# Two indirect transfers under way: a wait ahead of each of GpSimd's scatters and gathers

## The chip, the cores and the metric

The kernel runs on one core of a Trainium2 chip. The metric is the device time of one execution in microseconds (us). Differences under about 0.3% (4 us here) can't be told from no change. The engines are TensorE (PE in the profile; PEld is its weight load), VectorE (DVE), ScalarE (ACT), GpSimd (POOL) and SyncE (SP, which mostly starts transfers).

## The reference

The input is x, 8 images of 128 channels and 32 x 32 points, which are read as 8 x 1024 tokens of 128 numbers. Three layers follow one another, each with its input added to its output:

```python
x = _L0_conv_ref(x, ...)                    # attention over 1024 tokens, 8 heads of 16, softmax
t = _to_tokens(x)
t = t + _L1_attn_ref(_ln_t(t), Wq, Wk, Wv)  # "spike" attention: thresholds and a causal mask
t = t + _L1_ffn_ref(_ln_t(t), Wr, br, W1, b1, W2, b2)
x = _from_tokens(t, x)
```

The last layer is the one that matters here. Each token is given to one of eight experts, the one with the largest routing probability, and that expert's two layers (128 to 512 to 128, with a gelu between) are applied to it:

```python
routes = jnp.argmax(route_prob, axis=-1)
...
    h = jax.nn.gelu(xt @ w1 + bb1, approximate=False)
    y = h @ w2 + bb2
    return (acc + y * (routes == e)[:, None].astype(y.dtype), None)
```

## The kernel before

The 8192 tokens are 64 tiles of 128 tokens. They are handled in two portions: images 0 to 5 (48 tiles) and images 6 and 7 (16 tiles). The program is a row of blocks, one after another: the first attention, then for each portion a spike block (`spike_kernel`, its block ends in L649) and a routing block (`routing_kernel`, L885), then one block for the experts (`expert_kernel`, L1057) and one for the result (`result_kernel`, L1258). All engines meet at the end of each block: none starts the next one before the last has finished. Within a block each engine has its own written order, and semaphores hold it where it needs another's work.

The expert layer is sorted. The routing block works out for each token its row in a table in memory in which the tokens of one expert stand together (`pos`), and each expert's rows fill whole tiles: 55 tiles (slots) for the first portion, 23 + 1 spare for the second. GpSimd then **scatters**: one indirect transfer takes a tile of the normalised tokens (`z_all`, 128 rows of 512 bytes) to its 128 rows of `rows_in` (function `scatter`, L1233, the transfer in L1236). SP loads the slots of `rows_in` one after another, the experts are applied, and SP stores each slot to `rows_out`. At last GpSimd **gathers**: one indirect transfer brings the 128 rows of one tile of tokens from `rows_out` back into `z_all` (function `gather`, L1240, the transfer in L1245).

The 64 scatters and 64 gathers stand in five rows, each on GpSimd, each with nothing of GpSimd's between its transfers:

- 28 scatters of the first portion beside the second portion's spike block (`send_first`, L1357),
- its other 20 beside the second portion's routing block (`send_rest`, L1362),
- the 16 scatters of the second portion at the start of the expert block (L1374),
- the 48 gathers of the first portion, later in the expert block, once SP has said (`s_early`, L1099) that all first stores have landed (L1377),
- the 16 gathers of the second portion in the result block (L1384).

Before the change no transfer of a row waits for another. All scatters of a portion count on one semaphore (`s_sent[h]`), and SP waits for all of them ahead of the first load (L1076) and ahead of the second portion's loads (L1094). The gathers of one image, eight tiles, count on one semaphore (`s_back[b]`).

In the result block VectorE adds to each tile of `t_all` its gathered expert output (L1268). For each it waits until all eight tiles of that image are back (L1267). TensorE turns four tiles at a time (L1278), ScalarE copies them (L1287) and SP stores them (L1293).

Of the kernel before, what the change touches and what calls it, by code (L numbers as in the profile page):

```python
# [12 lines left out]
B, C, N = 8, 128, 1024  # L13
# [5 lines left out]
KT = N // P  # L19
# [16 lines left out]
def portion(h):  # L36


    tiles = PORTIONS[h] * KT
    return PORTIONS[h], tiles, sum(PORTIONS[:h]) * KT, tiles + E - 1, h * SECOND  # L40
# [976 lines left out]
def expert_kernel(nc, sb, psum, sem, weights, s_ew, s_sent, s_early, ident, slot_expert, slot_start, rows_in, rows_out,  # L1017
# [39 lines left out]
    with nc.Block() as block:  # L1057
        @block.sync
        def _(sp):
            def row(s):  # L1060

                return s * P if isinstance(s, int) else sp.snap(s * P)

            def load(s, r, turned=None):
                first = row(s)
                if turned is not None:
                    sp.wait_ge(s_turn, turned)
                sp.dma_start(x_in[:, r, :], rows_in[bass.ds(first, P), :]).then_inc(s_x[r], 16)

            def store(s, r, h):  # L1070
                first = row(s - portion(h)[4])
                sp.wait_ge(s_y, s + 1)
                sp.dma_start(rows_out[h][bass.ds(first, P), :], y[:, r, :]).then_inc(s_st[r], 16)


            sp.wait_ge(s_sent[0], 16 * portion(0)[1])  # L1076
            for s in range(RING):
                load(s, s)

            for s in range(1, AHEAD):  # L1080
                load(s + 3, (s + 3) % RING, s)
                if s >= 3:
                    store(s - 3, (s - 3) % RING, 0)

            def round_of(i, h):
                for j in range(RING):
                    n = AHEAD + j
                    load(i * RING + (n + 3), (n + 3) % RING, i * RING + n)
                    store(i * RING + (n - 3), (n - 3) % RING, h)

            with sp.Fori(0, FETCH) as i:
                round_of(i, 0)

            sp.wait_ge(s_sent[1], 16 * portion(1)[1])  # L1094
            with sp.Fori(FETCH, TURNOVER) as i:
                round_of(i, 0)
            for r in range(RING):
                sp.wait_ge(s_st[r], 16 * len(range(r, SECOND, RING)))
            sp.sem_inc(s_early, 1)  # L1099
            with sp.Fori(TURNOVER, ROUNDS - 1) as i:  # L1100
                round_of(i, 1)
            for s in range(SLOTS - RING, SLOTS):
                if s + 3 <= SLOTS:
                    load(s + 3, (s + 3) % RING, s)
                store(s - 3, (s - 3) % RING, 1)
            for s in range(SLOTS - 3, SLOTS):
                store(s, s % RING, 1)

            for r in range(RING):
                sp.wait_ge(s_st[r], 16 * len(range(r, SLOTS, RING)))  # L1110
# [119 lines left out]
            result(s, s, 0, of[0])  # L1230


def scatter(pool, h, t, z_all, pos, rows_in, s_sent):  # L1233


    pool.indirect_dma_start(rows_in, bass.IndirectOffsetOnAxis(ap=pos[:, t:t + 1], axis=0),  # L1236
                            z_all[:, t, :], None).then_inc(s_sent[h], 16)


def gather(pool, h, z_all, pos_out, rows_out, s_sent, s_back):  # L1240

    _, HT, T0, _, _ = portion(h)
    pool.wait_ge(s_sent[h], 16 * HT)
    for t in range(T0, T0 + HT):
        pool.indirect_dma_start(z_all[:, t, :], None, rows_out[h],  # L1245
                                bass.IndirectOffsetOnAxis(ap=pos_out[:, t:t + 1], axis=0)).then_inc(s_back[t // KT], 16)


def result_kernel(nc, sb, psum, sem, z_all, t_all, gain, ident, out, s_back, gpsimd_too):

    RING = 4
    out_t = sb("out_t", [P, RING, HALF], F32)
    ps = [psum(f"ps_out{i}", [P, HALF], F32) for i in range(RING)]
    s_add = sem("o_add")
    s_ot = sem("o_turn")
    s_oc = sem("o_copy")
    s_out = [sem(f"o_out{i}") for i in range(RING)]
    with nc.Block() as block:  # L1258
        @block.gpsimd
        def _(pool):  # L1260
            gpsimd_too(pool)

        @block.vector
        def _(dve):
            for t in range(TILES):

                dve.wait_ge(s_back[t // KT], 16 * KT)  # L1267
                dve.scalar_tensor_tensor(out=t_all[:, t, :], in0=z_all[:, t, :], scalar=gain[:, t:t + 1],  # L1268
                                         in1=t_all[:, t, :], op0=ALU.mult, op1=ALU.add).then_inc(s_add, 1)

        @block.tensor
        def _(pe):
            for n in range(2 * B):
                pe.wait_ge(s_add, 4 * (n + 1))
                if n >= RING:
                    pe.wait_ge(s_oc, n - RING + 1)
                for q in range(4):
                    mm = pe.transpose(ps[n % RING][:, q * P:(q + 1) * P], t_all[:, 4 * n + q, :], ident[:, :])  # L1278
                mm.then_inc(s_ot, 1)

        @block.scalar
        def _(act):
            for n in range(2 * B):
                act.wait_ge(s_ot, n + 1)
                if n >= RING:
                    act.wait_ge(s_out[n % RING], 16 * (n // RING))
                act.activation(out_t[:, n % RING, :], ps[n % RING][:, :], ACT.Copy).then_inc(s_oc, 1)  # L1287

        @block.sync
        def _(sp):  # L1290
            for n in range(2 * B):
                sp.wait_ge(s_oc, n + 1)
                sp.dma_start(out[n // 2, :, n % 2 * HALF:(n % 2 + 1) * HALF],  # L1293
                             out_t[:, n % RING, :]).then_inc(s_out[n % RING], 16)
            for r in range(RING):
                sp.wait_ge(s_out[r], 16 * len(range(r, 2 * B, RING)))


def build(nc, x, w_proj, b_proj, w_out, b_out, wq, wk, wv, wr, br, w1, b1, w2, b2, out):
# [4 lines left out]
    def allocators(ctx, tag=""):  # L1304

        return (lambda n, s, d: ctx.enter_context(nc.sbuf_tensor(n + tag, s, d)),
                lambda n, s, d: ctx.enter_context(nc.psum_tensor(n + tag, s, d)),
                lambda n: ctx.enter_context(nc.semaphore(n + tag)))

    with ExitStack() as top:  # L1310
        sb, _, sem = allocators(top)
# [12 lines left out]
        z_all = sb("z_all", [P, TILES, C], F32)  # L1324
        pos = sb("pos", [P, TILES], U32)
        pos_out = sb("pos_out", [P, TILES], U32)
# [8 lines left out]
        s_clear = sem("e_clear")  # L1335
        s_zero = sem("e_zero")
        s_early = sem("e_early")
        s_sent = [sem(f"e_sent{h}") for h in range(2)]
        s_back = [sem(f"e_back{b}") for b in range(B)]

        def clear_and_load(sp):

# [14 lines left out]
        def send_first(pool):  # L1357
            pool.wait_ge(s_zero, 16)
            for t in range(sent_beside):
                scatter(pool, 0, t, z_all, pos, rows_in, s_sent)  # L1360

        def send_rest(pool):  # L1362
            for t in range(sent_beside, portion(0)[1]):
                scatter(pool, 0, t, z_all, pos, rows_in, s_sent)
# [8 lines left out]
        def send_second_fetch_first(pool):  # L1373
            for t in range(portion(0)[1], TILES):  # L1374
                scatter(pool, 1, t, z_all, pos, rows_in, s_sent)
            pool.wait_ge(s_early, 1)
            gather(pool, 0, z_all, pos_out, rows_out, s_sent, s_back)  # L1377
# [4 lines left out]
        with ExitStack() as ctx:  # L1382
            result_kernel(nc, *allocators(ctx), z_all, t_all, gain, ident, out, s_back,
                          lambda pool: gather(pool, 1, z_all, pos_out, rows_out, s_sent, s_back))  # L1384
# [24 lines left out]
```

## Time and profile before

| | us |
|---|---|
| median of 3 runs (lowest to highest) | 1375.11 (1373.68 to 1377.56) |
| the profiled execution's own time | 1376.81 |
| its span, from the first to the last instruction | 1375.1 |
| busy: PE 1146.7, DVE 923.4, ACT 741.9, POOL 285.1 | |

The first 1073 us are the first attention and the first portion's spike and routing blocks; they hold no indirect transfer. The stretches after them, with what each engine is busy:

| stretch, us | what | PE | DVE | ACT | POOL |
|---|---|---|---|---|---|
| 1073 to 1115 | spike block, second portion | 26.59 | 29.77 | 6.61 | 27.73 |
| 1115 to 1144 | routing block, second portion | 10.69 | 13.45 | 4.20 | 20.44 |
| 1144 to 1270 | experts, up to the first gather | 113.11 | 61.18 | 66.47 | 15.45 |
| 1270 to 1337 | experts, beside and behind the gathers | 41.62 | 21.90 | 24.01 | 47.26 |
| 1337 to 1375.1 | result block | 13.42 | 17.13 | 9.56 | 24.64 |

An engine's busy time counts its instructions alone. For an indirect transfer that is the time in which GpSimd writes the transfer's commands; the data move afterwards, and the time to landing is counted from the instruction's start. "Idle before" an instruction is the time in which its engine did nothing just ahead of it, put down to what ended last: another engine's line, a DMA, or "issue" where the profile shows nothing that was waited for.

### The profile page before, as it was taken

To read this page: it belongs to the slowest core of one execution; us is meant where nothing else is said; L and a number is where in the kernel's file an instruction comes from. 1 tells how busy PE (TensorE), PEld (TensorE's weight loads), DVE (VectorE), ACT (ScalarE), POOL (GpSimd) and SP (SyncE) were. 2 spreads that over 40 slices of the span, in tenths; PEclk is the share of its full clock that TensorE was granted. 3 is DMA by queue.
4 is the path that set the end of the run, shared out by engine and by line. 5 is a ranking of instruction groups with operands and counts; after the bars stand their busy time and mean duration, and the time that the engine had idled before them with its cause. 6 is when DMAs were issued, how large, how long until landed. Compare 5 with 4: busy or idle time off the path is not lost. (4 is left out here: it accounts for less than half of the span.)

```text
span 1375.1 us, 21067 instructions
## 1 busy us (share of the span) xinstructions
PE 1146.7 (83%) x6982; PEld 515.5 (37%) x6983; DVE 923.4 (67%) x1620; ACT 741.9 (54%) x1525; POOL 285.1 (21%) x345
## 2 busy tenths in 40 slices
PE   2479999999999999999999999868767546999933
PEld 1012232232232232232232232235447345888822
DVE  3779878877877877877877886028874764444423
ACT  1037777777777777777777777831112113555512
POOL 2031031021022022022012000014300566000766
PEclk8579999999999999999999999979965757999966
DMA  3903533533533533533523520036000112222414
GB/s 92 160 16 82 96 63 81 97 62 82 96 63 82 96 63 81 97 62 82 97 47 81 97 47 6 11 102 193 0 1 0 39 41 87 62 61 59 115 54 151
DMA packets 72283, 99.81 MB, mean 73 GB/s; under 512 B 15888, under 2 KB 53136, under 8 KB 67600
## 3 DMA queue, kind: packets, MB, share of 16 engines
q1 hardware_dynamic: 68112, 90.44, 31.0%
q0 software_dynamic: 4096, 8.40, 2.0%
q8 instruction: 44, 0.72, 0.2%
q14 instruction: 31, 0.25, 0.1%
HBM read 67.27 MB, written 31.26 MB: 72 GB/s over the span
## 5 line engine op out<-in xcount | busy, mean ns | idle before, releaser
L533 DVE TENSOR_REDUCE neg_max<-slot 128x1 f32<-128x1024 f32 x512 | 605.4, 1219 | 136.7 <-PE slot L396 130.6
L467 ACT ACTIVATE probs<-ring 128x512 f32<-128x512 f32 x1024 | 557.4, 600 | 205.1 <-PE ring L386 199.8
L386 PE MATMUL ring<-stack 98*128 98x512 bf16 x1024 | 347.3, 387 | 11.4 <-ACT probs L467 7.3
L366 PE MATMUL acc<-probs,v_sb 128*32 128x512 f32 x2048 | 272.7, 605 | 0.1
L396 PE MATMUL slot<-twin_k,twin_q 48*128 48x512 bf16 x1024 | 207.0, 401 | 48.6 <-DMA twin_k<-parts_dram 27.2
L386 PEld LDWEIGHTS ring<-stack 98*128 98x128 bf16 x1024 | 80.8, 97 | 253.7 <-issue 186.3
L396 PEld LDWEIGHTS slot<-twin_k,twin_q 48*128 48x128 bf16 x1024 | 49.4, 93 | 293.0 <-issue 179.2
L1174 ACT ACTIVATE hid_t<-ps_h,b_of 128x128 f32<-128x128 f32 x312 | 89.2, 369 | 79.7 <-PE ps_h L1133 78.2
L336 POOL CAST m_parts<-neg_max 128x32 bf16<-128x32 f32 x16 | 3.4, 211 | 590.5 <-issue 500.4
L1245 POOL DMA_INDIRECT z_all<-rows_out,pos_out x64 | 71.9, 1123 | 130.3 <-SPq L1099 105.2
L1133 PE MATMUL ps_h<-xt,w_of 128*128 128x128 f32 x624 | 85.2, 280 | 14.6 <-DVE xt L1204 14.6
L1133 PEld LDWEIGHTS ps_h<-xt,w_of 128*128 128x128 f32 x624 | 77.1, 194 | 18.2 <-DVE w_of L1200 16.6
L1142 PE MATMUL ps_y<-w_sb,hid_t 128*128 x624 | 82.5, 275 | 0.3 <-ACT hid_t L1174 0.3
L1142 PEld LDWEIGHTS ps_y<-w_sb,hid_t 128*128 128x128 f32 x624 | 75.8, 192 | 0.5 <-issue 0.5
L1236 POOL DMA_INDIRECT rows_in<-z_all,pos x64 | 62.0, 969 | 22.1 <-issue 19.1
L366 PEld LDWEIGHTS acc<-probs,v_sb 128*32 128x32 f32 x2048 | 40.3, 108 | 66.9 <-issue 58.9
L1210 DVE TENSOR_TENSOR y<-ps_y,b_sb 128x128 f32<-128x128 f32 x78 | 22.5, 289 | 43.7 <-PE ps_y L1142 43.7
L1278 PE MATMUL ps_out<-ident,t_all 128*128 128x128 f32 x64 | 13.4, 352 | 42.8 <-DVE t_all L1268 42.8
L751 ACT ACTIVATE mask<-bank 128x512 bf16<-128x512 f32 (+3 forms) x32 | 11.4, 442 | 68.3 <-PE bank L717 68.3
L410 PE MATMUL ring<-xp,w_qk 128*128 128x512 f32 x64 | 37.6, 681 | 11.2 <-DVE b_q L503 11.2
L225 POOL CAST parts<-full 128x512 bf16<-128x512 f32 x28 | 17.1, 611 | 139.1 <-ACT full L484 139.1
L1268 DVE SCALAR_TENSOR_TENSOR t_all<-z_all,gain,t_all 128x128 f32<-128x128 f32 x64 | 17.1, 341 | 37.5 <-PEq L1057 21.1
(141 smaller groups left out, 1029.4 us busy)
## 6 DMA issues: line engine op xcount, KB each, us to landing
parts_dram<-parts SPq DMA_DIRECT2D x32, 384.0 KB, 5.4
stack<-parts_dram SPq DMA_DIRECT2D x32, 384.0 KB, 6.6
twin_q<-parts_dram SPq DMA_DIRECT2D x32, 256.0 KB, 7.6
stack<-parts_dram SPq DMA_DIRECT2D x32, 256.0 KB, 8.3
rows_in<-zeros SPq DMA_DIRECT2D x1, 5056.0 KB, 19.8
x_in<-rows_in SPq DMA_DIRECT2D x79, 64.0 KB, 1.7
rows_out<-y SPq DMA_DIRECT2D x78, 64.0 KB
xp<-in_x SPq DMA_DIRECT2D x8, 512.0 KB, 10.4
```

What stands on the lines that cost most here:

```text
L366: mm = pe.matmul(acc[32 * h:32 * h + 32, :], v_sb[s // G % 2][:, kt, s % G * HG + h, :], probs[:, j % PROBS, h, :], start=(kt == 0), stop= ...
L386: pe.matmul(out[:, :], stack[1][s % G][0:KROWS + MROWS, h, kt * P:(kt + 1) * P], stack[0][s % G][0:KROWS + MROWS, h, half * HALF:(half + 1 ...
L396: mm = pe.matmul(out[:, half * HALF:(half + 1) * HALF], twin_q[u % G][rows, h, qt * P:(qt + 1) * P], twin_k[u % G][rows, h, :], start=True ...
L410: pe.matmul(out[:, :], w_qk[s][:, :], xp[b % 2][:, half * HALF:(half + 1) * HALF], start=True, stop=True).then_inc(s_fill, 1)
L467: act.activation(probs[:, j % PROBS, i % HG, :], ps[:, :], ACT.Exp).then_inc(emptied, 1)
L533: dve.tensor_reduce(neg_max[u % 2][:, k:k + 1], ps[:, :], AX.X, ALU.max, negate=True).then_inc(emptied, 1)
L1133: mm = pe.matmul(ps_h[n % 2][:, k * P:(k + 1) * P], w1_of[:, n % 2, k * P:(k + 1) * P], xt[:, n % 2, :], start=True, stop=True)
L1142: mm = pe.matmul(ps_y[n % 2][:, 0:C], hid_t[:, n % 2, k * P:(k + 1) * P], w2_flat[:, bass.ds(start + k * C, C)], start=(k == 0), stop=(k = ...
L1174: last = act.activation(hid_t[:, n % 2, k * P:(k + 1) * P], ps_h[n % 2][:, k * P:(k + 1) * P], ACT.Gelu, bias=b1_of[:, n % 2, k:k + 1])
L1210: dve.tensor_tensor(y[:, n % RING, :], ps_y[n % 2][:, 0:C], tile_of(b2_sb, e), ALU.add).then_inc(s_y, 1)
L1236: pool.indirect_dma_start(rows_in, bass.IndirectOffsetOnAxis(ap=pos[:, t:t + 1], axis=0), z_all[:, t, :], None).then_inc(s_sent[h], 16)
L1245: pool.indirect_dma_start(z_all[:, t, :], None, rows_out[h], bass.IndirectOffsetOnAxis(ap=pos_out[:, t:t + 1], axis=0)).then_inc(s_back[t ...
```

## The change

Each portion's scatters count on two semaphores in turn, and so do all gathers. From the third one of a portion on, each scatter and each gather first waits until the second last one has landed. What waited for all scatters of a portion now waits for both counts (`all_sent`), and VectorE, ahead of each add, for the count that this tile's own gather makes complete.

```diff
-            sp.wait_ge(s_sent[0], 16 * portion(0)[1])
+            all_sent(sp, s_sent, 0)
...
-            sp.wait_ge(s_sent[1], 16 * portion(1)[1])
+            all_sent(sp, s_sent, 1)
...
+def all_sent(eng, s_sent, h):
+    for w in range(2):
+        eng.wait_ge(s_sent[h][w], 16 * (portion(h)[1] // 2))
+
+
 def scatter(pool, h, t, z_all, pos, rows_in, s_sent):
 
-
+    _, _, T0, _, _ = portion(h)
+    n = t - T0
+    if n >= 2:
+        pool.wait_ge(s_sent[h][n % 2], 16 * (n // 2))
     pool.indirect_dma_start(rows_in, bass.IndirectOffsetOnAxis(ap=pos[:, t:t + 1], axis=0),
-                            z_all[:, t, :], None).then_inc(s_sent[h], 16)
+                            z_all[:, t, :], None).then_inc(s_sent[h][n % 2], 16)
 
 
 def gather(pool, h, z_all, pos_out, rows_out, s_sent, s_back):
 
     _, HT, T0, _, _ = portion(h)
-    pool.wait_ge(s_sent[h], 16 * HT)
+    all_sent(pool, s_sent, h)
     for t in range(T0, T0 + HT):
+        if t >= T0 + 2:
+            pool.wait_ge(s_back[t % 2], 16 * (t // 2))
         pool.indirect_dma_start(z_all[:, t, :], None, rows_out[h],
-                                bass.IndirectOffsetOnAxis(ap=pos_out[:, t:t + 1], axis=0)).then_inc(s_back[t // KT], 16)
+                                bass.IndirectOffsetOnAxis(ap=pos_out[:, t:t + 1], axis=0)).then_inc(s_back[t % 2], 16)
...
-                dve.wait_ge(s_back[t // KT], 16 * KT)
+                dve.wait_ge(s_back[t % 2], 16 * (t // 2 + 1))
...
-        s_sent = [sem(f"e_sent{h}") for h in range(2)]
-        s_back = [sem(f"e_back{b}") for b in range(B)]
+        s_sent = [[sem(f"e_sent{h}{w}") for w in range(2)] for h in range(2)]
+        s_back = [sem(f"e_back{w}") for w in range(2)]
```

No instruction changes its place. On GpSimd, at the end of the expert block and in the result block, the order before is this (`e_sent` counts scatters, `e_early` is SP's word that the first stores have landed):

```order
L1112 UNCONDITIONAL_BRANCH [waits barrier_Pool_Activation_PE_DVE_SP_gather]
L1236 DMA rows_in<-z_all,pos 10112x128 x16
L1245 DMA z_all<-rows_out,pos_out 128x128 [waits e_sent0,e_early]
L1245 DMA z_all<-rows_out,pos_out 128x128 x47
L1057 UNCONDITIONAL_BRANCH
```

Now the first gathers of the expert block read so (`e_back0` and `e_back1` are the two counts of landed gathers):

```order
L1255 DMA z_all<-rows_out,pos_out 128x128 [waits e_sent01,e_sent00,e_early]
L1255 DMA z_all<-rows_out,pos_out 128x128
L1255 DMA z_all<-rows_out,pos_out 128x128 [waits e_back0]
L1255 DMA z_all<-rows_out,pos_out 128x128 [waits e_back1]
L1255 DMA z_all<-rows_out,pos_out 128x128 [waits e_back0]
```

Where 47 gathers followed one another without a wait, 46 of them have one, in turn on either count. On VectorE, in the result block, the adds and their waits, before (-) and the first of them now (+):

```order
-L1268 SCALAR_TENSOR_TENSOR t_all<-z_all,gain,t_all 128x128 [waits e_back5] x8
-L1268 SCALAR_TENSOR_TENSOR t_all<-z_all,gain,t_all 128x128 [waits e_back6] x8
-L1268 SCALAR_TENSOR_TENSOR t_all<-z_all,gain,t_all 128x128 [waits e_back7] x8
-L1258 UNCONDITIONAL_BRANCH
+L1273 UNCONDITIONAL_BRANCH [waits barrier_Pool_Activation_PE_DVE_SP_release]
+L1278 SCALAR_TENSOR_TENSOR t_all<-z_all,gain,t_all 128x128 [waits e_back0]
+L1278 SCALAR_TENSOR_TENSOR t_all<-z_all,gain,t_all 128x128 [waits e_back1]
```

Eight adds had one count for their image; now each add waits for the count that its own tile ends.

## Rows read from the trace of the kernel before

**Rows 1.** Chain that ended last, in order of time: start us, us, what.

```profile
1337.11 0.76 issue
...
1339.12 0.96 POOL z_all L1245
...
1340.38 10.45 POOL z_all L1245
...
1366.14 2.42 DMA z_all<-rows_out,pos_out
1368.56 0.03 issue
1368.59 0.35 DVE t_all L1268
...
1369.74 0.04 issue
1369.78 2.18 PE ps_out L1278 x8
1371.96 0.02 issue
1371.99 0.60 ACT out_t L1287
```

**Rows 2.** Busy time of each engine in two stretches ahead of block ends.

```profile
core 0: us, PE busy (x) PEld busy (x) DVE busy (x) ACT busy (x) POOL busy (x), PEclk, DMA share, GB/s
1318.00:1337.10 19.10, 0.00 (x0) 0.00 (x0) 0.00 (x0) 0.00 (x0) 10.40 (x11) 0.50 0.13 41
1139.00:1144.00 5.00, 0.00 (x0) 0.00 (x0) 0.00 (x0) 0.00 (x0) 2.26 (x3) 0.50 0.11 39
```

**Rows 3.** What SP waited for: us in total, times, longest us.

```profile
SPq L1057 <- PEq L1057: 19.1, 1, 19.1
```

**Rows 4.** POOL in order of time: start us, us, what, [idle before <- releaser].

```profile
1108.37 0.96 POOL L1236 DMA_INDIRECT rows_in<-z_all,pos  x1 [0.30 <-issue]
1115.40 0.21 POOL L893 MEMSET before<- 128x128 bf16 x1 [6.07 <-POOLq L649]
...
1116.74 1.00 POOL L1236 DMA_INDIRECT rows_in<-z_all,pos  x1 [0.16 <-issue]
...
1140.91 0.96 POOL L1236 DMA_INDIRECT rows_in<-z_all,pos  x1 [0.30 <-issue]
1144.91 0.96 POOL L1236 DMA_INDIRECT rows_in<-z_all,pos  x1 [3.04 <-POOLq L885]
...
1270.10 0.99 POOL L1245 DMA_INDIRECT z_all<-rows_out,pos_out  x1 [105.17 <-SPq L1099]
...
1330.75 0.94 POOL L1245 DMA_INDIRECT z_all<-rows_out,pos_out  x1 [0.30 <-issue]
1337.87 0.94 POOL L1245 DMA_INDIRECT z_all<-rows_out,pos_out  x1 [6.18 <-POOLq L1057]
...
1351.14 0.94 POOL L1245 DMA_INDIRECT z_all<-rows_out,pos_out  x1 [0.30 <-issue]
1352.38 0.94 POOL L1245 DMA_INDIRECT z_all<-rows_out,pos_out  x1 [0.30 <-issue]
...
1358.63 0.95 POOL L1245 DMA_INDIRECT z_all<-rows_out,pos_out  x1 [0.31 <-issue]
```

**Rows 5.** The scatters' line, L1236, over the whole span.

```profile
DMA to landing us min/median/max: 2.2/2.2/3.4
```

**Rows 6.** The gathers' line, L1245: idle before it, and landing.

```profile
  issue: 18.9, 62
...
DMA to landing us min/median/max: 2.4/2.5/12.8
```

**Rows 7.** DVE in order of time, in the result block.

```profile
1337.28 12.73 DVE L1268 SCALAR_TENSOR_TENSOR t_all<-z_all,gain,t_all 128x128 f32<-128x128 f32 x48 [21.09 <-PEq L1057]
1358.59 2.20 DVE L1268 SCALAR_TENSOR_TENSOR t_all<-z_all,gain,t_all 128x128 f32<-128x128 f32 x8 [8.58 <-DMA z_all<-rows_out,pos_out]
```

## Prediction

> **What bounds the kernel now.** I read the chain that ended last first. From the end back to 1337.10 us it is GpSimd's second row of gathers [rows 1]: sixteen of them, one of which lasts 10.45 us where its neighbours last 0.94 to 0.96, then the landing of the last one (2.42), and a short tail on VectorE, TensorE and ScalarE. The chain stops at a block's end (L1057), so the next question is who held that end. The busy time by stretch answers: from 1318.0 to 1337.1 TensorE, VectorE and ScalarE do nothing at all and GpSimd alone works, 11 gathers [rows 2]; SP waits 19.1 us at that same end [rows 3]. It is the same, for a shorter time, from 1139 to 1144, at the end of the second routing: only GpSimd works, three scatters [rows 2]. So three of the five rows of indirect transfers set the time: the 20 scatters of the second routing, the first 48 gathers, the last 16 gathers. The other two are covered: the 28 scatters beside the second spike stage are issued by 1109.33 and GpSimd's next work starts at 1115.40, and the 16 scatters at the start of the experts are followed by 105.17 us of idle GpSimd [rows 4].
>
> **What the change adds.** No instruction is removed. In each row of transfers all but the first two now wait for the second last one's landing; VectorE waits for each tile apart. How dense the transfers are now: the 48 gathers start from 1270.10 to 1330.75 [rows 4], 47 steps of 1.290 us, so 2.58 for two; the routing's 20 scatters from 1116.74 to 1140.91, 19 steps of 1.272, 2.54 for two; the last gathers, where nothing disturbs them, step 1.25 (1351.14 to 1366.14 in twelve) [rows 1, 4]. A gather lands 2.5 us after its start (2.4 at least), a scatter after 2.2 (3.4 at most) [rows 5, 6]. So about two are under way already. The new wait costs something only through what follows it: now the commands are queued ahead, then the next one can be started only after the landing has been seen. With w for the time from landing to the next start, two steps become landing + w.
>
> **The price of w.** The trace has no transfer that waits for a transfer. From below: VectorE starts 0.03 after a landing it waits for [rows 1]. From above: after the block's release GpSimd's first gather takes 0.76 to start, its set-up included [rows 1]. I take 0.30, the gap that GpSimd has ahead of each gather when it waits for nothing (18.9 us in 62 gaps) [rows 6]: the row nearest in kind, as it is the same engine starting the same instruction.
>
> Term 1, routing: 2.2 + 0.30 = 2.50 for two scatters against 2.54: hidden, except behind late landings: one of 3.4 would cost 3.4 + 0.30 - 2.54 = 1.2, but the median is also the least, so they are few. I take +0.3. Ends: 0 at w = 0.03; at w = 0.76 it is 2.96, nine pairs x 0.42 = +3.8. The VectorE work of that stage is over by 1139 [rows 2], so it covers nothing.
>
> Term 2, the first 48 gathers: 2.5 + 0.30 = 2.80 against 2.58, 23 pairs x 0.22 = +5.0. All of it is late at the block's end, since nobody else works there in the last 19.1 us. Ends: at 0.03 two steps would be 2.53, below 2.58, 0; at 0.76 3.26, 23 x 0.68 = +15.6.
>
> Term 3, the last 16 gathers. Their third starts when the first has landed: 1337.87 + 2.5 + 0.30 = 1340.67 instead of 1340.38, +0.3. It is the one of 10.45 us; I let it last as long. The fourth has its release by then and follows at once as now. The fifth must wait until the long one has landed: 1340.38 + 12.8 (the largest landing of rows 6) + 0.3 + 0.30 = 1353.78 against 1352.38 [rows 4], +1.4. Then five pairs to the fifteenth at 2.80 against 2.50, +1.5. Together +2.9. Ends: +1.0 at w = 0.03 (0.85 for the fifth, five times 0.03), at w = 0.76 2.3 + 3.8 = +6.1.
>
> Term 4, the tail, a gain. Now VectorE adds eight tiles at a time, after the last of their batch has landed [rows 7], and TensorE turns eight after that: from the landing at 1368.56 to the end of the last copy, 1371.99 + 0.60, 4.03 us [rows 1]. Tile by tile, only one add, four of the eight turns and the copy are left behind the last landing, with the short steps between them: 0.03 + 0.35 + 0.04 + 2.18 / 2 + 0.02 + 0.60 = 2.13 [rows 1]. Gain 1.9, whatever w is.
>
> Covered or not: the 28 scatters of the spike stage, by the same 2.50 against 2.54, cost nothing. Their cover is 6.07 us of idle GpSimd [rows 4], of which its own end of a block takes about 3 (3.04 idle at the routing's end) [rows 4]; at w = 0.76 they would be 13 x 0.42 = 5.5 later and overrun the other 3 by 2.5. SP now waits for two counts instead of one ahead of the experts' first loads; both belong to scatters that the block's end has waited for anyway.
>
> Sum: 0.3 + 5.0 + 2.9 - 1.9 = +6.3; ends 0 + 0 + 1.0 - 1.9 = -0.9 and 3.8 + 15.6 + 6.1 - 1.9 + 2.5 = +26.1. On the profiled execution's own 1376.81 that is 1383.1; its time is 1.7 above the median of the runs shown, 1375.11, and on the median it is 1381.4, my forecast.
>
> **A rule weighed at the long gather.** The row: it starts at 1340.38 and ends at 1350.83, and VectorE's 48 adds run without a break from 1337.28 to 1350.01 [rows 1, 7]. The Trainium skill's page "SBUF — State Buffer" (under "A bandwidth-pool intuition that's wrong") says that a DMA whose descriptors GpSimd writes can be held until a VectorE instruction gives back the port that the two share. By that rule VectorE's run, now 50 adds since two more tiles are there in time, would hold it 2 x 0.27 longer, 0.5 instead of the 0.3 above, and the sum would be +6.5. The trace agrees in part only: two gathers inside the same run last 0.94 and 0.96, and one at 1358.63 beside eight such adds 0.95 [rows 1, 4, 7].
>
> **Rivals.**
> Free waits: the next gather is made ready while the wait is open, and w is nearly nothing. For it: two are under way already, so the wait is met about when GpSimd would be ready. Against it: the smallest landing of a gather, 2.4, leaves under 0.2 of two steps (2.58), and every gather has 0.30 ahead of it. Then only term 4 and the long gather count: -0.9, 1374.2, no change. The Trainium skill's page "DMA: Bandwidth & Descriptors" (under "Anatomy of one DMA — SWDGE (gpsimd) path") gives about 2.0 us and the bytes over 436 GB/s for such a transfer; for 64 KB that makes an estimate of 2.15 us, by which waits would be free for gathers too. The landings of rows 6 disagree, 2.4 at least.
>
> A shorter block's end: GpSimd idles 6.18 us after the first 48 gathers but 3.04 after the routing's scatters [rows 4]. If the 3.1 between them is work piled up by commands queued ahead, two at a time would remove it: 1381.4 - 3.1 = 1378.3, still within no change. Against it: nothing shows what GpSimd does there.
>
> The long gather goes (the rival that ends not slower): its 9.5 us beyond 0.95 belong to what coincides with it, and starting 0.3 later or with the queue empty misses that. For it: it is the only one of 64. Against it: adds and output transfers go on for 9 us after its new start too. 1381.4 - 9.5 = 1371.9; it decides from a shortening by 2.2 on (6.3 less the 4.1 that can be told), and with free waits too, 1374.2 - 9.5 = 1364.7, the kernel would be faster.
>
> Dear waits: w nearer to 0.76, if the set-up of a transfer begins only after its wait is met. For it: the only row with a release in it. Against it: that release also starts a block. At the end +26.1, 1401.2; half way between, at w = 0.53, about 1391.
>
> **How the numbers follow.** Forecast 0.55 (its own range 1379 to 1386), free waits 0.13, shorter end 0.13, long gather gone 0.09, dear waits 0.10. What can be told from no change is about 0.3%, 4.1 us: 1371.0 and 1379.2. Slower: nearly all of the forecast, the dear waits and a little of the shorter end, 0.67. Faster: most of the case without the long gather if it meets cheap waits, and what I have not thought of, 0.08. No change: 0.25. The range reaches from the free waits, 1374, into the dear ones, 1391; it leaves out the long gather gone and the dearest waits, some 0.17.
>
> **What would show it.** Right: in the 48 gathers two steps of about 2.8, and 47 steps some 5 us longer; idle time ahead of each gather put down to a landing rather than to issue; scatters still at 2.54 for two; TensorE, VectorE and ScalarE idle for about 24 us before the block's end; one long gather, third of the last row, ending near 1357 (6 later in all); VectorE adding single tiles and about 2.2 us from the last landing to the last copy. Wrong: two steps of 2.6 or less, or of 3.2; a last row without a long gather; a block's end that comes 3 us after the last of the 48 gathers.

## The result, and the profile after

| | before | after |
|---|---|---|
| median, us (lowest to highest) | 1376.23 (1373.68 to 1377.73), 10 runs | 1384.88 (1381.46 to 1388.32), 9 runs |
| ratio of after to before, 95% interval | | 1.0064 (1.005 to 1.0077) |
| the profiled execution's own time, us | 1376.81 | 1381.85 |
| 28 + 20 scatters, first to last start | 67.06 | 67.49 |
| last of these to the first gather | 129.19 | 130.26 |
| first to last of the 48 gathers | 60.65 | 64.94 |
| last of the 48 to first of the last 16 | 7.12 | 7.19 |
| first to last of the last 16 gathers | 28.26 | 32.36 |
| last gather's start to the end | 8.95 | 7.09 |

The kernel is 0.64% slower, 8.65 us by the medians; +6.3 had been forecast. The profiled execution of after is one of its fastest, and it began its first scatter at 1070.74 us, 3.1 earlier than before's, ahead of anything that the change touches. So the lower half of the table counts from there. It is worked out from the start of each row's first and last transfer, and its six differences make +8.1.

GpSimd's two lines of transfers in the list of costly groups (busy us, mean ns, then idle time ahead and what ended it):

```profile
L1255 POOL DMA_INDIRECT z_all<-rows_out,pos_out x64 | 71.7, 1120 | 137.4 <-SPq L1099 103.7 <-DMA z_all<-rows_out,pos_out 24.8 <-POOLq L1057 6.2
L1244 POOL DMA_INDIRECT rows_in<-z_all,pos x64 | 62.2, 972 | 26.6 <-DMA rows_in<-z_all,pos 19.7 <-issue 3.8 <-POOLq L885 3.0
```

The idle time ahead of the gathers was 18.9 us of issue [rows 6]; now it is 24.8 us of waiting for a landing and 2.7 of issue (137.4 less the three shares named), 8.6 more. The landings of the gathers, then of the scatters, and SP's wait at the expert block's end, which was 19.1 [rows 3]:

```profile
DMA to landing us min/median/max: 2.3/2.5/13.8
...
DMA to landing us min/median/max: 2.2/2.2/3.9
```

```profile
SPq L1057 <- PEq L1057: 23.3, 1, 23.3
```

GpSimd and VectorE in order of time at the places of [rows 4, 7] (start us, us, what, idle before and its releaser):

```profile
1138.23 0.96 POOL L1244 DMA_INDIRECT rows_in<-z_all,pos  x1 [0.30 <-DMA rows_in<-z_all,pos]
1142.22 0.96 POOL L1244 DMA_INDIRECT rows_in<-z_all,pos  x1 [3.03 <-POOLq L885]
...
1268.49 0.98 POOL L1255 DMA_INDIRECT z_all<-rows_out,pos_out  x1 [103.66 <-SPq L1099]
...
1333.43 0.95 POOL L1255 DMA_INDIRECT z_all<-rows_out,pos_out  x1 [0.48 <-DMA z_all<-rows_out,pos_out]
1339.96 12.95 DVE L1278 SCALAR_TENSOR_TENSOR t_all<-z_all,gain,t_all 128x128 f32<-128x128 f32 x49 [25.27 <-PEq L1057]
1340.62 1.03 POOL L1255 DMA_INDIRECT z_all<-rows_out,pos_out  x1 [6.24 <-POOLq L1057]
1341.96 11.78 POOL L1255 DMA_INDIRECT z_all<-rows_out,pos_out  x1 [0.30 <-issue]
```

The long gather is still there, but it is now the second of the last row, not the third. It starts 2.00 us after the first add and ends at 1353.74, 0.83 us after VectorE's run of 49 adds (1339.96 + 12.95 = 1352.91). The chain that ended last runs through that gather, and behind it alternates between landings and a gap:

```profile
1341.96 11.78 POOL z_all L1255
1353.74 0.30 issue
1354.04 3.10 DMA z_all<-rows_out,pos_out
1357.14 0.26 issue
1357.40 2.49 DMA z_all<-rows_out,pos_out
1359.88 0.26 issue
...
1372.98 2.42 DMA z_all<-rows_out,pos_out
1375.40 0.03 issue
1375.42 0.36 DVE t_all L1278
1375.78 0.04 issue
1375.83 1.13 PE ps_out L1288 x4
1376.95 0.02 issue
1376.98 0.60 ACT out_t L1297
```

That gap is the w of the prediction, now read directly: 0.26 us from a landing to the start of the transfer that waited for it. In the chain of before GpSimd itself stood there, gather after gather; the DMA stood in it once [rows 1].

### The profile page after: what moved, and what is told of

The parts are those of the page before. It is cut to its first block and busy times, and to the rows that moved or that the text cites. A ratio compares the mean times of both kernels' runs of the same rounds, so it can differ in the third digit from the quotient of the medians.

```text
span 1380.1 us, 21070 instructions
## 1 busy us (share of the span) xinstructions
PE 1144.4 (83%) x6982; PEld 514.6 (37%) x6983; DVE 924.3 (67%) x1620; ACT 741.9 (54%) x1525; POOL 285.1 (21%) x345
## 5 line engine op out<-in xcount | busy, mean ns | idle before, releaser
L1255 POOL DMA_INDIRECT z_all<-rows_out,pos_out x64 | 71.7, 1120 | 137.4 <-SPq L1099 103.7
## 6 DMA issues: line engine op xcount, KB each, us to landing
xp<-in_x SPq DMA_DIRECT2D x8, 512.0 KB, 10.6
```

What stands on the lines that cost most here:

```text
L1255: pool.indirect_dma_start(z_all[:, t, :], None, rows_out[h], bass.IndirectOffsetOnAxis(ap=pos_out[:, t:t + 1], axis=0)).then_inc(s_back[t ...
```

## The experiments

Four theories are kept apart. The waits: each step of two is a landing plus w, and the sum of these steps is the cost. The scatters or the gathers alone carry it. The held gather: while VectorE runs one add behind the other, a gather stays open. And the stores or the place in the row hold it instead. Medians and ratios are against runs of the kernel before on the same chip.

| run | median us (runs) | before us (runs) | ratio, 95% interval |
|---|---|---|---|
| scatter waits alone | 1380.38 (12) | 1378.17 (31) | 1.0013 (0.9996 to 1.003) |
| gather waits alone | 1385.44 (8) | 1378.17 (31) | 1.0053 (1.0035 to 1.007) |
| three under way | 1378.21 (12) | 1378.17 (31) | 0.9997 (0.998 to 1.0013) |
| adds by tile alone | 1377.51 (12) | 1378.17 (31) | 0.9991 (0.9975 to 1.0006) |
| one under way | 1518.16 (1) | 1376.33 (7) | |
| early adds | 1374.24 (1) | 1376.33 (7) | |
| paced adds | 1366.98 (4) | 1376.33 (7) | 0.9923 (0.9902 to 0.9944) |
| merged | 1361.82 (4) | 1376.33 (7) | 0.9897 (0.988 to 0.9914) |
| late adds | 1382.69 (1) | 1376.89 (13) | |
| merged, two under way | 1371.48 (10) | 1376.89 (13) | 0.9964 (0.9952 to 0.9976) |

**Scatter waits alone, gather waits alone.** From the changed kernel, the first without

```diff
-        if t >= T0 + 2:
-            pool.wait_ge(s_back[t % 2], 16 * (t // 2))
```

and with VectorE's adds by image again; the second without

```diff
-    if n >= 2:
-        pool.wait_ge(s_sent[h][n % 2], 16 * (n // 2))
```

> Only the scatters wait for the second last landing; the gathers run without waits, and the adds wait for whole images as before. Theory (a step of two transfers becomes landing plus about 0.26 us): scatters land in 2.19, two steps are 2.53, so only late landings cost: +0.3 to +0.9 us in the second routing, the rest hidden, about 1377 against 1376.2 of before. Rival (the cost is made where the scatters are, in the routing and at the start of the experts, where the trace of the changed kernel shows +0.9 and +1.1): +2 us or more, 1378.2 and above.

> Only the gathers wait for the second last landing (and the adds wait tile by tile); the scatters run without waits. Theory: 23 pairs of the first 48 gathers at 2.46 + 0.26 against 2.58 with the late landings, +4 to +5; the last 16 about +4, the tail -1.9: +6 to +8 us, 1382 to 1384, nearly all of the change's cost. Rival (scatters and experts' start): less than +5.

The two excesses, 0.13% and 0.53%, make 0.66%, and the change has 0.64%. The gathers carry most of the cost: +7.3 us by the medians, within the 6 to 8 expected. That of the scatters can't be told from none (the interval is -0.04% to +0.30%), but it is not shown to be as small as expected either: the medians differ by 2.2 us, where the theory had 0.3 to 0.9 and its rival 2 or more. GpSimd's groups, of the run with scatter waits first, then of that with gather waits:

```profile
L1253 POOL DMA_INDIRECT z_all<-rows_out,pos_out x64 | 73.1, 1142 | 130.1 <-SPq L1099 105.0 <-issue 18.9 <-POOLq L1057 6.2
L1244 POOL DMA_INDIRECT rows_in<-z_all,pos x64 | 62.1, 970 | 26.5 <-DMA rows_in<-z_all,pos 19.9 <-issue 3.5 <-POOLq L885 3.0
```

```profile
L1253 POOL DMA_INDIRECT z_all<-rows_out,pos_out x64 | 71.5, 1117 | 141.7 <-SPq L1099 106.9 <-DMA z_all<-rows_out,pos_out 25.5 <-POOLq L1057 6.2
L1242 POOL DMA_INDIRECT rows_in<-z_all,pos x64 | 61.8, 965 | 22.1 <-issue 19.1 <-POOLq L885 3.0
```

With its waits the scatters' line idles 26.5 us instead of 22.1; the gathers', without SP's release and the block's end, 28.6 (141.7 less 106.9 and 6.2) instead of 18.9. The 48 gathers take 60.66 us from first to last start with scatter waits and 65.72 with gather waits, 60.65 before.

With scatter waits alone the last row's gathers and VectorE's adds are as in the kernel before, and yet the long gather is the second (VectorE and GpSimd in order of time):

```profile
1339.26 12.69 DVE L1276 SCALAR_TENSOR_TENSOR t_all<-z_all,gain,t_all 128x128 f32<-128x128 f32 x48 [21.09 <-PEq L1057]
...
1341.26 11.52 POOL L1253 DMA_INDIRECT z_all<-rows_out,pos_out  x1 [0.30 <-issue]
```

**Three under way.** The limit is the third last one: three semaphores in turn.

```diff
-        if t >= T0 + 2:
-            pool.wait_ge(s_back[t % 2], 16 * (t // 2))
+        if t >= T0 + 3:
+            pool.wait_ge(s_back[t % 3], 16 * (t // 3))
```

> Three semaphores in turn instead of two, each scatter and gather waits for the third last landing; adds tile by tile. Theory: landing plus 0.26 is 2.72 for a gather and 2.45 for a scatter, below three steps of 1.25, so no wait binds but behind the latest landings: steps as in before, only the tail's gain stays, -1 to -2 us, 1374 to 1375. Rival (a wait costs by being there, as commands can no longer be queued far ahead, and not by how far back it looks): +5 us or more remain.

The waits are free there: 60.61 us for the 48 gathers, and the idle time ahead of them, in their group, is issue again.

```profile
L1255 POOL DMA_INDIRECT z_all<-rows_out,pos_out x64 | 73.2, 1144 | 130.4 <-SPq L1099 105.2 <-issue 18.9 <-POOLq L1057 6.3
```

The tail is nearly as short as in the changed kernel (7.37 us from the last gather's start to the end, 8.95 before). The gain of 1 to 2 us that was expected from it does not show in the ratio, whose interval (0.998 to 1.0013) would just allow it. In the trace the long gather is the second one too, and the row of 16 takes 29.62 us instead of 28.26, which uses up most of the tail's gain.

**Adds by tile alone.** From the kernel before: each of the last 16 gathers counts on a semaphore of its own and VectorE waits for that; nothing limits the transfers.

```diff
-                dve.wait_ge(s_back[t // KT], 16 * KT)
+                dve.wait_ge(s_back[back_of(t)], 16 if t >= SINGLE else 16 * KT)
```

> No waits ahead of scatters or gathers; each of the last 16 gathers counts on a semaphore of its own, and VectorE adds those tiles one by one as they land. Theory: only the tail's gain, 4.03 - 2.18 us from the last landing to the last copy: -1.9, 1374.4, with one long gather as before. Rival (single adds beside the gathers cost GpSimd time, so the change's cost came from them): +2 us or more, with gathers longer than 0.95.

The gain of 1.9 that was expected can't be told from none. The tail takes 7.22 us, 1.73 less than before, and the row of 16 29.75 us, 1.49 more, again with the second gather held. VectorE and GpSimd in order of time at its start:

```profile
1338.16 12.95 DVE L1275 SCALAR_TENSOR_TENSOR t_all<-z_all,gain,t_all 128x128 f32<-128x128 f32 x49 [21.09 <-PEq L1057]
1338.76 1.10 POOL L1252 DMA_INDIRECT z_all<-rows_out,pos_out  x1 [6.18 <-POOLq L1057]
1340.16 11.78 POOL L1252 DMA_INDIRECT z_all<-rows_out,pos_out  x1 [0.30 <-issue]
```

Here the gathers run without waits as before, so the limit isn't needed to move the stall from the third to the second. Ahead of it the first gather lasts 1.10 us, not 0.94 [rows 4].

**One under way.** The wait is for the last one.

```diff
+        if t >= T0 + 1:
+            pool.wait_ge(s_back[t % 1], 16 * (t // 1))
```

> The change carried one step further: each scatter and each gather waits until the last one has landed. Waits theory (a pitch is the landing plus 0.26 us until the next one starts, nothing else): a scatter every 2.2 + 0.26 = 2.46 us instead of 1.27, a gather every 2.45 + 0.26 = 2.71 instead of 1.25 where nothing is held. The first 48 gathers then take about 47 x 1.45 = 68 us longer than before, the 20 scatters of the second routing block about 22 us longer, the 28 scatters beside the second spike block outlast it by about 30 us, and the last row is about 20 us longer; the whole about 140 us over the kernel before, some 1516 us. Rival (the landing itself is stretched by the transfers that run beside it, so that a lone one lands sooner): pitches under 2.2 us and a whole under +110 us.

1518.16 against some 1516. A scatter each 47.39 / 19 = 2.49 us, a gather each 128.67 / 47 = 2.74. From the chain that ended last, and then the landing of all gathers:

```profile
1479.55 2.44 DMA z_all<-rows_out,pos_out
1481.99 0.26 issue
1482.25 2.42 DMA z_all<-rows_out,pos_out
1484.67 0.26 issue
```

```profile
DMA to landing us min/median/max: 2.4/2.4/12.4
```

A lone gather lands hardly sooner than one of two (a median of 2.4 against 2.5), so the rival, with steps under 2.2, falls, and w is 0.26 at both depths. The Trainium skill's page "DMA: Bandwidth & Descriptors" ("Anatomy of one DMA — SWDGE (gpsimd) path"), by which 2.15 us had been estimated for such a transfer, is not borne out: these landings, with no other gather beside them, take 2.4 at least.

**Early adds.** From the kernel before: VectorE does the adds of the first 48 tiles at the end of its expert work, unpaced.

```diff
+        def first_adds(dve):
+            for t in range(portion(0)[1]):
+                landed(dve, s_back, t)
+                add(dve, t, t_all, z_all, gain, s_add)
```

> From the kernel before: VectorE does the adds of the first 48 tiles at the end of its work in the expert block, an image as soon as its eight gathers have landed, without any pacing; so some 32 adds stand in one run of about 8.5 us from 1316 us on, beside the gathers of the fifth image. Theory (a gather is held while VectorE runs one add behind the other, and let go 0.83 us after the run's end): the long gather moves out of the last row into the expert block, where one of about 7 to 9 us ends about 0.8 us after the run; the row of 48 gathers is late by about 7 us and the last row has no gather over 1.3 us, shorter by 9.5; the whole -2 us, some 1374. Rival (what holds the gather are the twelve result stores that leave in a burst at the start of the result block, or the place in that row): the row of 48 is as before, and a gather of 10 to 12 us stays among the first three of the last row.

VectorE and GpSimd in order of time, at the end of the expert work and at the start of the last row:

```profile
1316.76 8.48 DVE L1247 SCALAR_TENSOR_TENSOR t_all<-z_all,gain,t_all 128x128 f32<-128x128 f32 x32
1317.64 1.07 POOL L1263 DMA_INDIRECT z_all<-rows_out,pos_out  x1 [0.30 <-issue]
1319.01 7.04 POOL L1263 DMA_INDIRECT z_all<-rows_out,pos_out  x1 [0.31 <-issue]
1326.36 0.94 POOL L1263 DMA_INDIRECT z_all<-rows_out,pos_out  x1 [0.30 <-issue]
...
1344.74 0.95 POOL L1263 DMA_INDIRECT z_all<-rows_out,pos_out  x1 [6.18 <-POOLq L1057]
1345.99 0.96 POOL L1263 DMA_INDIRECT z_all<-rows_out,pos_out  x1 [0.30 <-issue]
1347.25 0.95 POOL L1263 DMA_INDIRECT z_all<-rows_out,pos_out  x1 [0.31 <-issue]
```

The stall has followed the run of adds into the expert block: 7.04 us, until 0.81 us after the run's end (1316.76 + 8.48 = 1325.24, 1319.01 + 7.04 = 1326.05). The row of 48 is 6.2 us longer (66.86), and the last row, whose twelve stores still leave at its start, has no long gather and takes 18.87 us instead of 28.26. The whole is 1374.24, near the 1374 expected; a single run, whose time alone can't be told from before's. By the trace, stores and place fall.

**Paced adds.** The same, but three adds behind each landing from the 33rd gather on.

```diff
+            for j in range(16):
+                landed(dve, s_back, 32 + j)
+                for t in range(3 * j, 3 * j + 3):
+                    add(dve, t, t_all, z_all, gain, s_add)
```

> As the run with early adds, but VectorE does three adds behind each landing from the 33rd gather on, so that no run of adds is longer than some 0.8 us. Theory (the run of adds holds the gather): no gather over 1.3 us anywhere, the row of 48 as long as before (60.65 us), the last row shorter by about 9.5 us; the whole about 1366 to 1368 (ratio about 0.993). Rival (stores or place): the long gather stays in the last row and the time is that of the kernel before.

No gather over 1.2 us anywhere: the 48 in 60.76 us, the 16 in 18.77, the median at 1366.98. The first adds came closer together than meant, fifteen with one short gap (VectorE and GpSimd in order of time):

```profile
1316.91 4.19 DVE L1247 SCALAR_TENSOR_TENSOR t_all<-z_all,gain,t_all 128x128 f32<-128x128 f32 x15
1317.74 0.94 POOL L1263 DMA_INDIRECT z_all<-rows_out,pos_out  x1 [0.30 <-issue]
1318.98 0.94 POOL L1263 DMA_INDIRECT z_all<-rows_out,pos_out  x1 [0.30 <-issue]
1320.23 0.94 POOL L1263 DMA_INDIRECT z_all<-rows_out,pos_out  x1 [0.30 <-issue]
```

Fifteen at the early run's 0.265 would take 3.98. The other 0.2 stand in one place: the first twelve run without a break until 1320.16, and the thirteenth starts at 1320.22. The gather that started 2.07 us after the first add was done by 1319.92, ahead of that gap, and it was not held. So twelve adds in a row held nothing, where 32 and more held a gather each time; that gaps between adds let a gather pass is not shown.

**Merged.** The result work stands in the expert block, behind each engine's last expert instruction; SP says when the last stores have landed, and GpSimd goes on to the last 16 gathers.

```diff
             gather(pool, 0, z_all, pos_out, rows_out, s_sent, s_back)
+            pool.wait_ge(s_late, 1)
+            gather(pool, 1, z_all, pos_out, rows_out, s_sent, s_back)
...
+        for t in range(TILES):
+            landed(dve, s_back, 32 + t // 2)
+            add(dve, t, t_all, z_all, gain, s_add)
```

> The result work moves into the expert block, behind each engine's last expert instruction, so that no block end stands between the 48 gathers and the last 16: GpSimd goes on to the last 16 as soon as the last expert stores have landed (long before it gets there). VectorE adds four tiles behind the landing of each pair of gathers from the 33rd on, so that its adds are paced; PSUM has room for two result banks instead of four. No limit on the transfers under way. Theory: the block's end (6.2 us between two gathers) and the long gather (9.5 us over the usual) both go, and the last image's adds follow its pairs (about 1.2 us): about -16.5 us, some 1360 us (ratio about 0.988). Rival (the 6.2 us are a landing that the next gathers have to wait for in any case, or the pairs of adds hold gathers): -7 to -10 us, some 1367.

The same view, between the two rows of gathers:

```profile
1331.34 0.95 POOL L1267 DMA_INDIRECT z_all<-rows_out,pos_out  x1 [0.31 <-issue]
1331.81 1.14 DVE L1251 SCALAR_TENSOR_TENSOR t_all<-z_all,gain,t_all 128x128 f32<-128x128 f32 x4 [1.34 <-DMA z_all<-rows_out,pos_out]
1332.59 0.95 POOL L1267 DMA_INDIRECT z_all<-rows_out,pos_out  x1 [0.30 <-issue]
```

The 48th and 49th gathers (1331.34, 1332.59) are 1.25 us apart instead of 7.12. The kernel is 1.0% faster than before, the best of this study. It was to be 1360 and is 1361.82.

**Late adds.** The changed kernel with one instruction more ahead of the adds of the result block:

```diff
+            dve.memset(idle[:, :], 0.0)
```

> The changed kernel, with one extra VectorE instruction (a 128x512 zero into a spare tile, about 0.4 us by the 128x512 copies of the expert block) ahead of the first add of the result block, so that the run of adds begins some 0.4 us later against the gathers of the last row. It is to tell why the long gather is the second of that row here and was the third in the kernel before. Theory (where the run stands against the gathers decides: a gather that starts up to 1.84 us after the run's first add passes, the one that starts 2.00 us after it or later is held until 0.83 us after the last add): the second gather starts about 1.5 us into the run and passes, the third starts about 3 us into it and is held, some 10.5 us instead of 11.8; the stall ends 0.4 us later than in the changed kernel, with one gather fewer behind it (-1.35); about -0.9 us in all. Rival (the limit of two under way makes the second the long one, whatever the run does): the second stays the long one, at 11.4 to 11.8 us, and the row ends about 0.4 us later.

The same view, at the start of the last row:

```profile
1342.72 13.09 DVE L1280 SCALAR_TENSOR_TENSOR t_all<-z_all,gain,t_all 128x128 f32<-128x128 f32 x50
1342.86 0.94 POOL L1255 DMA_INDIRECT z_all<-rows_out,pos_out  x1 [6.25 <-POOLq L1057]
1344.11 0.97 POOL L1255 DMA_INDIRECT z_all<-rows_out,pos_out  x1 [0.31 <-issue]
1345.78 10.85 POOL L1255 DMA_INDIRECT z_all<-rows_out,pos_out  x1 [0.70 <-DMA z_all<-rows_out,pos_out]
```

With two under way, the third is held again once the adds begin later, until 0.82 us after their end (1356.63, 1355.81). The row of 16 takes 30.90 us instead of 32.36. By this trace the limit didn't choose the gather; where the run stands against the row did.

**Merged, two under way.** The merged kernel with the change of this study in it; its VectorE waits for the same pairs.

```diff
+        if t >= 2:
+            pool.wait_ge(s_back[t % 2], 16 * (t // 2))
```

> The kernel with the result work merged into the expert block, and in it the change of this study: each scatter and each gather waits until the second last one has landed. No gather is held there, so the price of the waits stands alone. By the pitches of the changed kernel (2.65 us to 2.75 us for two gathers instead of 2.50; scatters as in the run with scatter waits alone): the 48 gathers +4 to +5 us, the last 16 +1.5 us, scatters +1 to +2 us, together about +7 us on the merged kernel, some 1369 us (ratio to the kernel before about 0.9945). Rival (what was paid in the changed kernel came from its last row, where one more gather stands behind the held one): +3 us at most on the merged kernel, some 1365 us or less.

The gathers' group, and their landing:

```profile
L1270 POOL DMA_INDIRECT z_all<-rows_out,pos_out x64 | 61.8, 965 | 133.7 <-SPq L1100 104.4 <-DMA z_all<-rows_out,pos_out 25.5 <-issue 3.8
```

```profile
DMA to landing us min/median/max: 2.4/2.6/3.3
```

Where no gather is held and no tail shortens, the limit costs 0.67% (0.9964 less 0.9897), some 9 us (each kernel is measured against before on its own chip; the two intervals together leave some 6 to 12), where 7 was expected and the rival had 3 at most. By the trace the 48 gathers take 66.46 us against 60.74, the last 16 22.13 against 18.89, both more than reckoned. The median landing is 2.6, as it is in the merged kernel without the limit; that the adds beside the gathers lengthen it is not shown.

## Why the prediction was right, and where it was not

The direction, the place and the mechanism held; the size was short by 2.35 us (6.3 against 8.65; the interval of the ratio, 0.5% to 0.77%, makes 6.9 to 10.6). Term by term:

- **w.** 0.30 was taken, 0.26 measured, in every step of two chains. Free waits (0.03) and dear waits (from 0.53 on) are out.
- **Term 1, routing, +0.3.** The row of 20 takes 25.09 us from first to last start instead of 24.17, +0.92, and +0.48 with scatter waits alone. From the first of the 28 it is +0.43 (the table), as the row of 20, counted from that point, began 0.49 earlier. "Hidden, except behind late landings" is what the trace shows: most scatters of that row have 0.30 ahead of them, as they had before, and two have 0.59 and 0.91, behind late landings. The term was too small by some 0.2 to 0.6.
- **Term 2, 48 gathers, +5.0.** +4.3 in the trace of after, +5.1 with gather waits alone. SP's wait at the block's end grew by 4.2 (19.1 to 23.3), all of it uncovered, as the term had it.
- **Term 3, last 16 gathers, +2.9: the step that failed.** +4.1. The prediction let the third gather stay the long one and start 0.3 later. It was the second: one more gather stands behind the stall, about 1.3 us. The runs with adds by tile and with three under way have the second one held too, and no wait that costs anything; against their rows of 16 (29.75 and 29.62) the waits alone make +2.6 to +2.7, close to the term. So the size of the waits was right, and what was missed is that the stall's place is loose: in before's trace the second started 1.84 us into the run and passed; in the traces of five other kernels it started at 2.00 and was held. One of these, scatter waits alone, has the row and the adds of before unchanged, so the place can differ without the change, and how often before itself has the second held isn't known: one execution of it was traced.
- **Term 4, tail, -1.9.** -1.86, read from the last gather's start to the end.
- **The block's end.** Its idle time is 6.24 against 6.18, so the shorter block's end falls: its length doesn't depend on how many transfers are queued.
- **The long gather goes.** It did not; it moved one place forward.
- **Not in the sum:** +1.1 from the last scatter of the routing block to the first gather. The change isn't needed for it: the merged kernel and that with adds by tile, whose scatters are as before, have 130.94 and 130.89 there; three under way has 129.41. It goes with TensorE's granted clock at the start of the experts. TensorE does nothing in the last 5 us of the routing block [rows 2] and begins the experts at 0.50 (1.2 GHz); the rise to 1.00 (2.4 GHz) comes later in some traces than in others. In the 4 us that begin 9 us after the last scatter TensorE is busy throughout, at a mean clock of 0.91 in before (1149.91 to 1153.91) and 0.64 in after (1147.23 to 1151.23), which makes an estimate of 4 x 0.27 = 1.1 us lost; three under way has 0.89, adds by tile and merged 0.50. What sets the moment of the rise is open.

So of the trace's +8.1, 1.1 goes with the clock and some 1.3 with the place of the stall, and neither needs the change. Without them +5.7 is left against the sum's 6.3. How much of the medians' 8.65 they make isn't known.

The rule weighed in the prediction came nearer than I had let it. The Trainium skill's page "SBUF — State Buffer" ("A bandwidth-pool intuition that's wrong") has a DMA whose descriptors GpSimd writes held until VectorE gives the port back, told there of one `tensor_copy`. In the nine traces with a run of 32 or more adds, one gather is held in each and ends 0.81 to 0.83 us after the last add; early adds move it with the run, paced adds remove it. The page's "DVE-end + ~115 ns" is shorter than the 0.83 here, which is to the instruction's end and so may hold the rest of its 0.94 us of writing; no row shows the release itself. What the lock alone doesn't explain is which gather is caught. In each of the nine those that started 0.14 to 1.84 us into the run passed, and the held ones started at 2.00 to 3.49. But the start alone doesn't decide: beside the paced adds one that started 2.07 us into a run of twelve passed. What does is open.

## What to carry to other kernels

A limit on transfers under way is nearly free as long as it is deeper than (landing + 0.26) divided by the step at which the engine can start them. Here that is 2.5 + 0.26 over 1.29 for the gathers, a little above two: two costs 0.6%, three nothing that can be told, one 10%. For the scatters it is 2.2 + 0.26 over 1.27, just below two, and their row of 20 still lost 0.5 to 0.9 us behind late landings. So divide before limiting, and where the quotient is near the limit expect to pay at every step of the row. A long instruction among equal ones is worth a look at what ran beside it to the same end: here pacing VectorE's adds brought 0.8%, more than the limit took.

## What the chip showed that was not expected

- A gather of 64 KB that takes GpSimd 0.94 us stays open for 7.0 to 11.8 us beside a run of 32 to 50 VectorE adds with two inputs, to 0.81 to 0.83 us behind the run. Runs of 8 (2.2 us) hold none of the gathers beside them, nor did a run of twelve (3.2 us).
- GpSimd's idle time at the expert block's end is 6.18 to 6.27 us with one, two, three or any number of gathers under way, and 3.03 to 3.05 at the routing block's end behind scatters. Taking the block's end away gave it back.
